# Two attention and feed-forward layers on eight cores: both value buffers cleared behind the first projections, all jobs placed anew, 14 matmuls on zeros left out

### What is the reference?

```python
x = x + attn_a(layernorm(x));  x = x + ffn(layernorm(x))
x = x + attn_b(layernorm(x));  x = x + ffn(layernorm(x))      # x: (16, 512, 128) float32

def attn(x, qkv_w, qkv_b, out_w, out_b):       # 16 heads of 8
    q, k, v = split(x @ qkv_w + qkv_b)
    q, k = apply_rotary(q), apply_rotary(k)
    weights = softmax((q @ k.T) * 8 ** -0.5)
    return (weights @ v) @ out_w + out_b

def ffn(x, gamma, beta, w1, b1, w2, b2):       # w1, w2 dequantized from integers, 512 wide
    h = (x - mu) * rsqrt(var + eps) * gamma + beta
    return x + 0.5 * (silu(h @ w1 + b1) @ w2 + b2)
```

### What does the change do?

The first run of 14 matmuls on zeros is empty (the second, of 24, stays). The first value buffer's clearing is no longer GpSimd's first work; both clearings are jobs, and each waits until the first projection has filled its bank. All places are new. In the head, the statistics, normalizations, transposes and projections of the second sequence come earlier, and both of its normalizations stand ahead of the first "max".

```diff
-WARM_UP = (14, 24)
+WARM_UP = (0, 24)
...
 PLACES = {
     ('warm_up',): (-64.15, -29.82),
-    ('ln_stat',): (-54.74, -54.73, -18.10, 4.23, 42.58, 56.02, 72.05, 88.25),
-    ('ln_in',): (-41.99, -41.88, 3.09, 10.16, 45.73, 57.46, 73.33, 89.32),
-    ('x_t',): (-54.95, -48.41, 3.95, 11.58, 46.16, 59.48, 78.43, 91.89),
-    ('pick_tables',): (-44.31,),
-    ('qk',): (-30.33, -30.32, 6.53, 18.21, 49.27, 61.56, 80.33, 92.79),
-    ('swap',): (-57.15, -35.13, 12.26, 18.31, 49.97, 62.31, 81.56, 94.45),
+    ('ln_stat',): (-103.05, -103.04, -17.10, -17.09, 44.71, 57.26, 75.61, 88.12),
+    ('ln_in',): (-86.83, -42.49, -2.89, -2.88, 44.97, 58.78, 80.30, 89.39),
+    ('x_t',): (-64.08, -63.14, 0.40, 0.41, 48.01, 60.53, 80.74, 91.18),
+    ('pick_tables',): (-41.61,),
+    ('qk',): (-44.18, -43.18, 2.43, 6.31, 48.70, 61.72, 81.91, 91.88),
+    ('swap',): (-230.31, -10.17, 4.06, 19.72, 49.37, 62.86, 84.31, 95.51),
...
-    ('v',): (1.08, 2.14, 18.60, 27.44, 74.08, 79.17, 101.29, 103.43),
+    ('v',): (3.46, 3.59, 4.25, 27.63, 63.13, 80.32, 84.12, 102.95),
...
-    ('clear',): (-3.89,),
+    ('clear',): (-31.70, -31.69),
...
-            clear_v(0)
             for job in JOBS:
...
                 elif kind == "clear":
-                    clear_v(1)
+                    pool.wait_ge(vec_filled, VEC["qk", 0, 0] + 1)
+                    clear_v(u)
```

More of the change, by code:

```diff
@@ L80 @@
-    ('swap',): (-57.15, -35.13, 12.26, 18.31, 49.97, 62.31, 81.56, 94.45),
[L81 to L93, removed]
[9 rows of a table removed]
-    ('split_max',): (0.56, 9.93, 13.25, 16.29, 21.95, 25.31, 26.38, 28.62, 39.27, 40.15, 44.57, 48.42, 51.63, 54.04,
-        58.20, 64.60, 78.45, 79.40, 83.11, 89.03, 89.76, 99.40, 101.22, 102.76, 107.55, 108.00, 114.60, 122.33, 124.54,
-        127.26, 129.14, 130.94),
@@ L106 @@
-    ('clear',): (-3.89,),
[L107 to L110, removed]
[8 rows of a table removed]
-    ('constants',): (-50.04, -24.13),
[9 rows of a table removed]
-    ('part_out', 0): (None, None, -2.67, 10.99, 53.99, 64.57, 88.94, 102.87),
@@ L130 @@
[L130 to L151, removed]
@@ L152 @@
-    ('layer_weights',): (-29.53,),
+    ('ln_stat',): (-103.05, -103.04, -17.10, -17.09, 44.71, 57.26, 75.61, 88.12),
[4 more added lines that the diff above has]
+    ('swap',): (-230.31, -10.17, 4.06, 19.72, 49.37, 62.86, 84.31, 95.51),
+    ('rope',): (-38.97, -38.96, -12.33, 16.85, 48.16, 63.08, 86.60, 98.05),
@@ new lines @@
+    ('rope_sum',): (-23.02, -23.01, -1.80, 23.27, 54.88, 65.53, 87.51, 99.10),
+    ('split_hi',): (-59.62, -37.38, 10.89, 24.42, 57.30, 67.63, 89.40, 98.84),
+    ('split_rest',): (-22.49, -22.48, 0.56, 23.17, 57.95, 66.59, 88.44, 100.57),
+    ('first_parts',): (-254.97,),
+    ('split_mid',): (-19.35, -19.34, 15.82, 26.79, 59.81, 67.73, 92.06, 99.56),
+    ('split_lo',): (-17.29, -17.28, 5.20, 27.86, 59.42, 67.64, 95.97, 103.02),
+    ('other_parts',): (-109.89,),
+    ('stack',): (-91.16, -90.72, -51.07),
@@ new lines @@
+    ('prepare',): (-91.07,),
+    ('pick', 1): (-6.58, 0.24),
+    ('pick', 0): (-14.19, -14.18),
+    ('max',): (0.30, 1.30, 2.30, 3.30, 4.30, 5.30, 6.32, 7.30, 8.31, 9.30, 10.30, 11.31, 12.32, 13.30, 14.31, 15.30,
[9 rows of a table added]
+    ('split_max',): (-13.37, -1.78, -1.77, 1.91, 12.37, 19.13, 29.51, 32.45, 35.58, 35.59, 42.96, 46.77, 48.86, 51.46,
+        59.61, 63.19, 74.20, 81.71, 85.33, 94.90, 96.20, 100.30, 103.23, 106.83, 108.91, 108.92, 112.17, 118.43,
+        118.53, 127.83, 130.53, 148.03),
+    ('clear',): (-31.70, -31.69),
@@ new lines @@
+    ('max_t',): (5.98, 10.15, 15.26, 18.40, 22.28, 25.01, 28.62, 34.19, 38.15, 42.00, 44.81, 50.91, 54.95, 58.33,
+        62.51, 71.08, 78.98, 85.63, 89.08, 93.38, 96.23, 99.62, 103.79, 109.28, 113.13, 116.29, 121.14, 123.99, 128.70,
+        133.55, 135.70, 139.32),
+    ('exp',): (7.36, 9.25, 10.55, 11.54, 12.82, 14.11, 15.98, 16.96, 17.48, 18.46, 19.69, 20.54, 21.57, 22.57, 23.37,
[8 rows of a table added]
+    ('constants',): (-67.92, -46.99),
[9 rows of a table added]
+    ('part_out', 0): (None, None, -33.94, 23.38, 59.63, 68.11, 89.33, 102.27),
@@ new lines @@
+    ('weights',): (10.57, 11.24, 11.70, 18.68, 22.83),
+    ('part_out', 1): (None, None, -13.54, 27.90, 60.83, 68.92, 93.72, 102.46),
+    ('part_out', 2): (None, None, 8.51, 27.99, 61.98, 70.39, 93.73, 103.40),
+    ('x_biased',): (25.83, 32.39, 39.97, 59.12, 80.68, 108.29, 150.16, 177.54),
+    ('low_stack',): (None, 22.80, 64.95, 96.35),
+    ('o_copy',): (27.06, 41.63, 59.56, 78.37, 101.81, 118.52, 133.67, 158.08),
+    ('o_t',): (27.66, 43.32, 59.70, 78.71, 103.28, 119.29, 136.16, 165.41),
@@ new lines @@
+    ('high_stack', 0): (None, 31.52, 75.48, 107.34),
+    ('attn_t',): (29.17, 44.64, 61.29, 79.75, 103.63, 121.19, 139.50, 173.42),
+    ('high_stack', 1): (None, 32.99, 76.71, 112.35),
+    ('out',): (29.79, 45.49, 63.12, 80.58, 104.85, 121.94, 145.36, 182.22),
+    ('high_stack', 2): (None, 33.92, 82.22, 119.62),
+    ('post_stat',): (30.31, 46.20, 63.14, 81.21, 105.16, 129.94, 155.98, 189.14),
+    ('ln_post',): (32.70, 50.28, 66.16, 81.98, 105.55, 131.92, 161.88, 196.08),
+    ('x2_base',): (39.57, 48.61, 69.86, 82.21, 111.38, 134.20, 173.93, 213.42),
@@ new lines @@
+    ('h_t',): (35.91, 51.12, 71.26, 84.11, 108.37, 132.36, 162.16, 200.75),
+    ('fc1', 0): (39.80, 53.86, 72.30, 85.40, 110.99, 135.01, 166.28, 201.04),
+    ('silu', 0): (39.74, 53.45, 71.06, 85.83, 110.49, 134.35, 178.35, 204.56),
+    ('fc1', 1): (39.93, 56.23, 72.32, 86.35, 118.76, 163.44, 198.42, 203.08),
+    ('silu', 1): (39.84, 55.42, 73.35, 86.59, 118.60, 165.51, 198.48, 224.97),
+    ('fc2', 0): (42.78, 56.32, 73.79, 86.94, 132.14, 178.42, 199.03, 271.97),
+    ('fc2', 1): (44.60, 56.92, 74.22, 88.04, 132.42, 192.25, 230.35, 315.08),
@@ L153 @@
+    ('layer_weights',): (-109.44,),
     ('store', 0): (None, None, None, None, 129.46, 145.46, 161.46, 177.46),
     ('store', 1): (None, None, None, None, 129.47, 145.47, 161.47, 177.47),
-    ('chunks',): (-35.73,),
-    ('v_column',): (7.94,),
-    ('bias_out',): (16.07, 76.54),
+    ('chunks',): (-40.34,),
+    ('v_column',): (-75.56,),
+    ('bias_out',): (18.51, 59.67),
 }
```

### What did one profiled run look like?

The page is one execution under the profiler, slowest core; times in us unless marked ns, Lnnn a source line. Parts: engine busy times, 40 slices in busy tenths (PEclk is TensorE's granted clock), DMA queues, the critical chain, the costliest instruction groups (busy, mean ns, idle before and its releaser), DMA issues.

```text
span 279.7 us, 6500 instructions; the slowest of 8 cores (270.5 to 279.7 us)
## 1 busy us (share of the span) xinstructions
PE 245.7 (88%) x2366; PEld 122.7 (44%) x2366; DVE 208.2 (74%) x323; ACT 184.3 (66%) x367; POOL 134.1 (48%) x280
## 2 busy tenths in 40 slices
PE   7797797897999899997996899985989999997896
PEld 2643222444346446543553463332354443452485
DVE  3689898987778879997259989974579989980062
ACT  1113377776786878798861678873587788888721
POOL 6104249765392459467632665660334424118133
PEclk9799659999799999999999999998699999999999
DMA  6535373255400000215620202665000000000001
GB/s 141 111 109 159 112 232 114 81 149 156 135 1 4 1 4 5 59 53 153 164 74 0 77 4 81 169 169 154 1 4 2 4 1 15 12 2 4 4 10 46
DMA packets 32231, 19.40 MB, mean 69 GB/s; under 512 B 1732, under 2 KB 31560, under 8 KB 32200
## 3 DMA queue, kind: packets, MB, share of 16 engines
q1 hardware_dynamic: 32008, 18.92, 24.7%
q10 hardware_dynamic: 192, 0.07, 0.1%
HBM read 11.05 MB, written 7.67 MB: 67 GB/s over the span
## 4 chain that ended last, share of the span: by engine, by line
PE 60%; DMA 9%; ACT 9%; DVE 9%; issue 8%; POOL 2%; SPq 1%; ACTq 0%; DVEq 0%; POOLq 0%
PE o_bank L707 18%; PE act_bank L688 13%; PE vec_bank L675 9%; ACT probs L848 6%; PE vec_bank L832 5%; DMA qk_stack<-max_rows 5%; PE act_bank L823 5%; DVE neg_max L944 4%; PE act_bank L774 2%; PE act_bank L646 2%; DMA x_all<-in_x 2%; PE act_bank L818 1%; DMA qk_stack<-qk_dram 1%; DMA qk_dram<-parts 1%; PE vec_bank L754 1%
## 5 line engine op out<-in xcount | busy, mean ns | idle before, releaser
L944 DVE TENSOR_REDUCE neg_max<-vec_bank 128x2 f32<-128x1024 f32 x128 | 151.5, 1217 | 22.3 <-PE vec_bank L675 22.0
L848 ACT ACTIVATE probs<-act_bank 128x512 f32<-128x512 f32 x256 | 139.0, 595 | 38.3 <-PE act_bank L688 32.8
L707 PE MATMUL o_bank<-probs,v_sb 128*32 128x256 f32 x1024 | 77.4, 399 | 0.2 <-ACT o_sb L861 0.2
L688 PE MATMUL act_bank<-qk_stack 64*128 64x256 bf16 x512 | 52.5, 282 | 17.2 <-ACT probs L848 9.6
L675 PE MATMUL vec_bank<-qk_stack 64*128 64x512 bf16 x256 | 50.9, 403 | 4.6 <-DVE neg_max L944 3.3
L688 PEld LDWEIGHTS act_bank<-qk_stack 64*128 64x128 bf16 x512 | 18.7, 95 | 53.7 <-ACT probs L848 29.0
L1150 POOL CAST max_parts<-neg_max 128x8 bf16<-128x8 f32 x32 | 6.2, 194 | 70.1 <-DVE neg_max L944 65.1
L707 PEld LDWEIGHTS o_bank<-probs,v_sb 128*32 128x32 f32 x1024 | 24.4, 111 | 29.0 <-issue 13.1
L675 PEld LDWEIGHTS vec_bank<-qk_stack 64*128 64x128 bf16 x256 | 13.0, 97 | 25.0 <-DVE neg_max L944 10.7
L993 DVE SCALAR_TENSOR_TENSOR act_sb<-fc_t,act_bank 128x512 f32<-128x512 f32 x16 | 11.0, 684 | 11.3 <-ACT fc_t L914 11.1
L832 PE MATMUL vec_bank<-w,act_sb 128*128 128x128 f32 x128 | 17.4, 283 | 0.6 <-DVE act_sb L993 0.3
(11 more groups left out here) (100 smaller groups left out, 280.2 us busy)
## 6 DMA issues: line engine op xcount, KB each, us to landing
qk_stack<-qk_dram SPq DMA_DIRECT2D x10, 512.0 KB, 5.1
qk_dram<-parts SPq DMA_DIRECT2D x20, 192.0 KB, 2.3
qk_stack<-qk_dram SPq DMA_DIRECT2D x4, 384.0 KB, 4.4
qk_dram<-parts SPq DMA_DIRECT2D x12, 128.0 KB, 2.1
qk_dram<-parts SPq DMA_DIRECT2D x3, 288.0 KB, 3.1
rows_sb<-in_row_t SPq DMA_DIRECT2D x1, 704.0 KB
trig<-in_trig_t SPq DMA_DIRECT2D x2, 256.0 KB, 5.0
qk_stack<-qk_dram SPq DMA_DIRECT2D x2, 256.0 KB, 4.3
```

What stands on the lines that cost most here:

```text
L688: mm = nc.tensor.matmul(banks[s][:, a * HT:(a + 1) * HT], k_stack[item % 2][rows, 2 * g + a, kc * P:(kc + 1) * P], q_stack[item % 2][rows, ...
L707: mm = nc.tensor.matmul(o_bank[32 * j:32 * j + 32, HT * pair:HT * pair + HT], v_sb[item % 2][:, kc, col:col + VCOLS], probs[:, e % PBUF, s ...
L848: nc.scalar.activation(probs[:, u % PBUF, s].rearrange("p a n -> p (a n)"), act_bank[n % ACT_RING][:, :], ACT.Exp, scale=SCALE).then_inc(a ...
L944: nc.vector.tensor_reduce(neg_max[:, n % 2, qt, :, a], vec_bank[:, first:first + 2, :], AX_X, ALU.max, negate=True).then_inc(vec_read, 1)
```

### What were the times without the change?

| | before |
|---|---|
| time, median of two executions | 281.43 us (281.06 to 281.8) |
| the profiled execution's own time | 281.46 us |
| its span on the slowest core (core 0) | 279.7 us |
| spans of the eight cores | 270.5 to 279.7 us |
| granted TensorE clock, core 0 / all cores | 0.951 / 0.951 to 0.981 |
| TensorE busy | 245.7 us (88%) |
| VectorE busy | 208.2 us (74%) |
| ScalarE busy | 184.3 us (66%) |
| GpSimd busy | 134.1 us (48%) |
| chain that ended last: TensorE / DMA / ScalarE / VectorE / issue / GpSimd | 60% / 9% / 9% / 9% / 8% / 2% |

### Faster or slower?

New time over old: 0.947, so faster.

The changed kernel took 265.82 us (median of 11 executions, 264.61 to 267.19) against 281.37 us before (10 executions, 279.73 to 284.51). The ratio is 0.947, with a 95% interval of 0.944 to 0.950: 15.6 us faster.

The account below looks back on a forecast made before the run. The first 30 us were taken as bound by a chain of latencies, not GpSimd or TensorE. Sum: 281.4 - 0.2 (clears) + 0.5 (matmuls) - 1.5 (earlier projections), about 280.2 us; range 275.2 to 286.0 us.

Parts of the forecast that it names:

- Later places trade waits in both directions: Behind the head: the new places of later jobs gain some waits and lose others, put at zero.
- The second sequence's earlier projections: Head: projections and swap ahead of the fifth reduction can shorten the 3.60 us between rope products; 1.5 us net off.
- The clears cost nothing in their new place: Head: both clears, 1.91 us each, move into GpSimd's idle stretch; neither was on the path; 0.2 us saved.
- The 14 matmuls on zeros bought nothing: Head: these 5.32 us delay nothing; without them the clock may rise 0 to 1 us later, 0.5 us lost.
- The way to 287 us: Half clock through 16 projection passes, 3.1 us more, plus similar waits at the layer change; slower by over 2%: 0.12.

### Why was the prediction wrong?

The main cause of the 15.6 us is the new order of jobs behind the head. Shown: with the old matmuls on zeros and the old clearing put back, the new order alone took 266.05 us, and the changed kernel 265.82 us. With only the three named parts (the 14 matmuls left out, the two clears moved) in the old order the kernel took 285.35 us. The gain is spread over both layers. At equal named parts, the new order from the change of layer on brings 285.35 - 276.23 = 9.1 us alone, and the new order until the end of that change 285.35 - 276.04 = 9.3 us alone; together they bring 19.5 us. The change of layer is counted in both, and putting its old order back into the changed kernel costs 4.4 us, so the two halves bring more together than apart, by about 5.5 us (an estimate: 19.5 - 9.1 - 9.3 + 4.4, where the executions of each kernel spread over 3 us).

What all its parts have in common is seen on TensorE: its idle time behind the first exponential, mean of the cores, is 27.3 us before, 23 to 24 us with either half of the new order, and 17.2 us after. The pages of the slowest cores put the largest part of it ahead of the transposed scores, before and after:

```profile
L688 PE MATMUL act_bank<-qk_stack 64*128 64x256 bf16 x512 | 52.5, 282 | 17.2 <-ACT probs L848 9.6
```

```profile
L688 PE MATMUL act_bank<-qk_stack 64*128 64x256 bf16 x512 | 51.9, 279 | 11.2 <-ACT probs L848 7.4
```

It is the long waits that went. From 48 us on, TensorE waits 20 times for over 1.5 us on the eight cores before, at 65 to 70, at 147 to 154 and at 188 to 194 us, 12 times for the maximum's rows and 8 times for VectorE's maximum; after, never for more than 1.2 us. With them went the 12 spells of half clock that stood at the same places, 6.4 us a core before and none after.

The rest of the shorter span is busy time, as some projections of the second sequence have moved into the head and TensorE spends less time at 1.2 GHz. Since such a microsecond counts as half in the mean clock, that is (1 - 0.968) x 2 x 274.6 = 17.6 us a core before, and (1 - 0.981) x 2 x 261.4 = 9.9 us after. The clock alone does not make the gain: if TensorE had been busy in all of these 7.7 us, full clock would save half of them, 3.9 us at most (an estimate). That the clock rose because the waits went is argued from the traces and was not tried apart.

Point by point:

- *"Later places trade waits in both directions, which I put at zero."* This is the step that failed. The prediction took the unread part of the order for noise of mean zero. The new places from the change of layer on, which are nothing but later places, took the old order from 285.35 to 276.23 us: 9.1 us. All that lies behind the head measured about 15 us on the median core (13.1 us in all, with a head 2.0 us longer). TensorE was 88% busy, and 12% of 279.7 us is 34 us of idle time. A page of before listed its causes: 17.2 us ahead of the transposed scores, 9.6 us of it behind ScalarE.
- *The second sequence's earlier projections shorten the chain by 1.5 us net.* The mechanism was there: the rope products of the second sequence start 8.5 us earlier and follow each other without the 3.60 us pause. The size and the place were off. It isn't seen at the first exponential, which starts 2.0 us later, but the 113th starts 131.6 - 125.6 = 6.0 us earlier (medians read off the traces), together with all else that is new in the first layer. How much of it this one move brings was not tried.
- *The clears cost nothing in their new place, 0.2 us saved.* Right as far as the trace shows: they run in GpSimd's idle time from 10.4 to 14.6 us. They were not moved alone.
- *The 14 matmuls on zeros bought nothing, 0.5 us lost.* Mis-sized. It was read from one core, number 0, whose granted clock was 0.50 while the projections ran. On the seven others these 16 passes took 3.6 to 3.7 us before, against 5.0 us on core 0. After the change the median is 5.2 us. So the clock was at 2.4 GHz for the projections on most cores, and without the matmuls the passes take 1.5 us more. With the clears moved as well, the named parts made the old order slower by 2.0% (0.9 to 3.1%). In the new order the same parts made no difference that could be measured (266.05 and 265.82 us).
- *The way to 287 us: half clock through all passes, and new waits at the change of layer.* Neither came. The passes took at most 6.1 us, 2.4 us over the others' 3.7 us before, and the change of layer (113th to 145th exponential) became 1.7 us shorter.
- *The range, 275.2 to 286.0 us, and the chance of 0.11 for faster by over 2%.* Both followed from the zero above. Places that differ for nearly every job are a large change even if each step of it is small, and the range should have said so.

The Trainium skill, page "TensorE: Matmul & The Clock Gate", section "What's actually happening", says that the clock starts at 1.2 GHz, that the number of slow matmuls at the start varies from run to run, and that the cost of this ramp is under 1% of a typical kernel. The variation is seen here between the cores of one execution: after the change, with no matmuls on zeros ahead, the 16 passes took 4.6 to 6.1 us. The named parts together, of which the ramp is one, cost 2.0% in the old order and nothing measurable in the new; the ramp alone was not measured.

What is not settled: which moves within the first layer make its 7.1 us, and why the head's 1 to 2 us vanish in the new order. One wait alone explains little. With one load of the stack issued later, TensorE's longest wait for the maximum's rows on core 0 between 150 and 200 us fell from 3.24 to 1.24 us and the time didn't move (ratio 1.002, 0.996 to 1.007), but other cores waited more, and the sum of these waits over the cores stayed at 16.9 us against 16.5 us. That such waits matter in sum is argued from the traces: in the new order no core waits for the rows over 0.3 us between 150 and 200 us, and ScalarE's exponentials 145 to 193, which lie there, take 37.1 to 37.2 us on every core, against 39.0 to 45.2 us before.

### What carries over to other kernels?

Where several engines work through one ordered list of jobs, read the whole list's idle time before calling a new order neutral: a busy share of 88% on TensorE left 27 us of idle time behind the head, in waits of at most 3.2 us on the slowest core, and a better order removed 10 us of it. Start the first stage of the next item (here the maxima) while the last one still has work for the engines behind it: that was worth 4.4 us in the new order. And read a clock effect from all cores of an execution, since a single core can be the exception.

### What did the runs show of the hardware?

- Spells of 1.2 GHz come with waits, and the cores of one execution differ in them. Before, the record of core 0 has such spells at 9.1 to 12.5, 29.5 to 43.2, 70.5 to 73.9 and 193.4 to 200.2 us, and core 2 only at 24.3 to 31.1 and 68.7 to 72.1 us; their spans are 279.7 and 272.9 us. The spell at 193.4 us begins inside TensorE's wait of 3.24 us. From 48 us on, each of the 12 spells before begins during a TensorE wait of 1.6 to 3.2 us or at most 2.0 us after its end, and 8 of the 20 waits of over 1.5 us have no spell behind them. After, all spells of over 0.3 us lie between 29 and 48 us.
- Over the 96 core spans of twelve executions after, a core's span grows by 0.28 us for each us at half clock (a fitted line, correlation 0.63).
- Rows of 8 KB, issued among 1,024 KB of loads on another queue, took 5.65 us to free TensorE, against 1.70 us where little else was on its way (at 154.49 us in the same chain).
